# A vision tower on 8 cores: row softmax on queries' rows, values by image, and a new order of both attentions

### What is the reference?

```python
h = tok(x)                       # layernorm of 768 pixels, @ W_proj, layernorm, class token, + pos
# first attention: 16 heads, keys of 16, values of 64
q, k, v = l2norm(q), l2norm(k), l2norm(v)
aggr = square(relu(q @ k.T)) @ v
h = h + (tanh_norm(aggr) * tanh(silu(gates))) @ Wout
# experts: 2 shared, 16 routed, the 4 most probable with softmax weights
h = h + sum(gelu(ln(h) @ up[e]) * gate[e] @ down[e])
# second attention: 16 heads of 64, causal
q, k, v = ln(h) @ Wq, ln(h) @ Wk, ln(h) @ Wv
h = h + softmax(where(causal, -max, q @ k.T / 8)) @ v @ Wo + bo
# last layer, quantised per token and per channel
amax = max(abs(ln(h)), 1e-8); x_q = round(ln(h) / (amax / 127))
h = h + (x_q @ w_q.T) * x_scale * w_scale + bias
```

### Which lines change?

The two small loads on ScalarE's queue change places. The last layer's bias row is computed after the embedding. In the first attention the variance comes before the scores, the key and query lengths after the second half of the values; the first half of the mixing stands between the two halves of the gates; zero matmuls are added ahead of the projection and two taken away behind it. The routing weights are spread over the partitions with 4 wide matmuls from a tile that VectorE builds. In the second attention the values have the two images in separate matmuls and head pairs on the two partition halves; scores are computed once, by query rows; VectorE takes the row maximum, subtracts it, sums the exponentials and scales them; TensorE turns the weights and multiplies them with the values. The second image's values are made after the scores. The quantised last weights are turned after the second projection, and not ahead of the second attention. The floor of the step is a constant. Tiles, banks and semaphores follow from that.

```diff
-        plan_act = [("feature_par", par[:, :], d["feature_par"]), ("small", small[:, :], d["small"]),
-                    ("masks", masks[:, :, :], d["masks"])]
+        plan_act = [("small", small[:, :], d["small"]), ("feature_par", par[:, :], d["feature_par"]),
+                    ("masks", masks[:, :], d["masks"])]
...
 
             pe.wait_ge(on["warm_ready"], 1)
-            keep_clock(9, 7)
+            keep_clock(6, 3)
             loaded(pe, "small")
             pe.matmul(psum[:, 2, 0:DIM], pick[:, 0:1].to_broadcast([SMALL_ROWS, 128]), vals, start=True, stop=True)
             pe.matmul(psum[:, 2, DIM:], shift_rows, vals, start=True, stop=True).then_inc(on["rows_full"], 1)
-            pe.matmul(psum[:, 3, 0:DIM], pick[:, 2:3].to_broadcast([SMALL_ROWS, 128]), vals, start=True, stop=True
-                      ).then_inc(on["last_bias_full"], 1)
+            embedded = psum[:, 7, 0:DIM]
+            pe.matmul(embedded, bias_rows, vals, start=True, stop=False)
+            keep_clock(2, 3)
...
                         made.then_inc(on["patch_t_full"], 1)
-            keep_clock(3, 7)
-            embedded = psum[:, 7, 0:DIM]
-            pe.matmul(embedded, bias_rows, vals, start=True, stop=False)
+            keep_clock(2, 3)
...
-            keep_clock(9, 4)
+            pe.matmul(psum[:, 5, 0:DIM], pick[:, 2:3].to_broadcast([SMALL_ROWS, 128]), vals, start=True, stop=True
+                      ).then_inc(on["last_bias_full"], 1)
+            keep_clock(6, 3)
...
             values_rows(x_t[0], w_val, 5, 0, "v_full")
+            variance(0)
 
             pe.wait_ge(on["k_copied"], 1)
...
-            variance(0)
-            pe.wait_ge(on["qk_squared"], 2)
+            loaded(pe, "w_val1")
+            values_rows(x_t[0], w_val, 0, 1, "v_full")
             for m in range(4):
                 for t in range(2):
                     made = pe.matmul(norm_slot[SLOT * t:SLOT * t + SLOT, 8 * m:8 * m + 8],
                                      qk_sq[:, m, SLOT * t:SLOT * t + SLOT], of_head, start=True, stop=True,
                                      tile_position=(0, SLOT * t), skip_group_check=True)
             made.then_inc(on["norm_full"], 1)
-            loaded(pe, "w_val1")
-            values_rows(x_t[0], w_val, 7, 1, "v_full")
+            keep_clock(1, 7)
+            pe.wait_ge(on["qk_inverted"], 1)
             spread_rstd(0)
...
             pe.wait_ge(on["xs_ready"], 1)
-            pe.wait_ge(on["relu_done"], 2)
-            for n in range(2):
+
+            def gate(n, b):
+                pe.wait_ge(on["v_copied"], 2)
                 loaded(pe, f"w_gate{n}")
                 for p in range(HALF):
...
 
...
+            gate(0, 0)
             mix_values(0)
+            gate(1, 5)
             mix_lengths(0)
             mix_values(1)
+            keep_clock(2, 7)
             mix_lengths(1)
+            keep_clock(6, 7)
             spread_factors(0, 0)
             loaded(pe, "w_out0")
             project(0)
-            spread_factors(1, 1)
+            spread_factors(1, 5)
             project(1).then_inc(on["proj_full"], 1)
 
-            keep_clock(2, 0)
             residual_mean(1, "h_ready", 1)
             keep_clock(2, 0)
             pe.wait_ge(on["x_ready"], 2)
...
-            pe.wait_ge(on["routed_ready"], 1)
+            pe.wait_ge(on["route_diag_ready"], 1)
             pe.wait_ge(on["mix_gated"], 2)
-            for g in range(EXPERT_GROUPS):
-                for e in range(SHARED if g == 0 else 0, PER_GROUP):
-                    col = PER_GROUP * g + e - SHARED
-                    made = spread_heads(lambda t: route[:, col:col + 1], psum[:, 2 + g, e * ROWS:(e + 1) * ROWS], ident)
-                made.then_inc(on["route_bc_full"], 1)
+            pe.wait_ge(on["rstd_bc_copied"], 1)
+            for first, last, banks in ((0, 10, 3), (10, ROUTED, 5)):
+                for b in range(IMAGES):
+                    rows = slice(SLOT * b, SLOT * b + SEQ)
+                    made = pe.matmul(psum[:, banks + b, 0:(last - first) * SEQ], ones[rows, :],
+                                     route_diag[rows, first:last, :], start=True, stop=True,
+                                     tile_position=(SLOT * b, 0), skip_group_check=True)
+            made.then_inc(on["route_bc_full"], 1)
...
-            pe.wait_ge(on["w_quantised"], 1)
-            for k in range(KD):
-                for m in range(KD):
...
             pe.wait_ge(on["x_ready"], 3)
-            loaded(pe, "w_v10")
-            values_rows(x_t[2], w_v1, 0, 0, "v1_full")
+
+            def values1(b, bank):
+                for k in range(KD):
+                    for t in range(2):
+                        loaded(pe, f"w_v1{t}")
+                        made = pe.matmul(psum[SLOT * t:SLOT * t + SLOT, bank, :], x_t[2][:, k, SLOT * b:SLOT * b + SLOT],
+                                         w_v1[:, t, k, :], start=(k == 0), stop=(k == KD - 1),
+                                         tile_position=(0, SLOT * t), skip_group_check=True)
+                made.then_inc(on["v1_full"], 1)
...
+            def scores(u, banks):
+                for b in banks:
+                    pe.matmul(psum[:, b, 0:HALF * SEQ], ident_b[:, :],
+                              masks_b[:, :].unsqueeze(1).to_broadcast([128, HALF, SEQ]),
+                              start=True, stop=False, skip_group_check=True)
+                pe.wait_ge(on["q1_copied"], u + 1)
+                pe.wait_ge(on["k1_copied"], u + 1)
+                for p in range(HALF):
+                    for t in range(2):
+                        at = slice(SLOT * t, SLOT * t + SLOT)
...
+                            made = pe.matmul(psum[SLOT * b:SLOT * b + SEQ, banks[t], p * SEQ:(p + 1) * SEQ],
+                                             q1_t[at, HALF * u + p, cols], k1_t[at, HALF * u + p, cols],
+                                             start=False, stop=True, tile_position=(SLOT * t, SLOT * b),
+                                             skip_group_check=True)
+                made.then_inc(on["score1_full"], 1)
+
+            def turn_scores(u, bank):
+                pe.wait_ge(on["attn1_ready"], u + 1)
+                for p in range(HALF):
+                    made = pe.transpose(psum[:, bank, 128 * p:128 * (p + 1)], attn1[:, HALF * u + p, :], ident)
+                made.then_inc(on["attn1_t_full"], 1)
+
+            def mix_values1(u, banks):
...
+                    for b in range(IMAGES):
+                        for t in range(2):
+                            at = slice(SLOT * t, SLOT * t + SEQ)
+                            made = pe.matmul(psum[SLOT * t:SLOT * t + SLOT, banks[t], p * ROWS + SEQ * b:p * ROWS + SEQ * (b + 1)],
+                                             val1[at, b, (HALF * u + p) * DV:(HALF * u + p + 1) * DV],
+                                             attn1_t[at, HALF * u + p, SEQ * b:SEQ * (b + 1)], start=True, stop=True,
+                                             tile_position=(SLOT * t, SLOT * t), skip_group_check=True)
...
+            values1(0, 0)
             variance(2)
-            loaded(pe, "w_v11")
-            values_rows(x_t[2], w_v1, 1, 1, "v1_full")
...
+            queries_keys(w_q1, "w_q1", 0, 2, "q1_full")
+            queries_keys(w_k1, "w_k1", 0, 3, "k1_full")
             pe.wait_ge(on["masks_ready"], 1)
-            pe.wait_ge(on["v1_copied"], 2)
-            pe.wait_ge(on["q1_copied"], 2)
-            pe.wait_ge(on["k1_copied"], 1)
-            scores(0, (0, 1), 0, q1_t, k1_t, "score1_full")
-            pe.wait_ge(on["k1_copied"], 2)
-            scores(1, (4, 5), 0, q1_t, k1_t, "score1_full")
-            scores(0, (2, 3), 1, k1_t, q1_t, "score1_t_full")
-            shift(0, (2, 3))
-            scores(1, (0, 1), 1, k1_t, q1_t, "score1_t_full")
-            shift(1, (0, 1))
-            denominators(0)
-            mix_values1(0)
-            denominators(1)
-            mix_values1(1)
-            spread_inverse(0, 1)
-            loaded(pe, "w_out1")
...
-
-            spread_inverse(1, 0)
+            scores(0, (4, 5))
+            queries_keys(w_q1, "w_q1", 1, 2, "q1_full")
+            queries_keys(w_k1, "w_k1", 1, 3, "k1_full")
+            pe.wait_ge(on["v1_copied"], 1)
+            scores(1, (0, 1))
+            values1(1, 2)
+            turn_scores(0, 3)
+            mix_values1(0, (4, 5))
+            turn_scores(1, 6)
             project1(0)
+            mix_values1(1, (0, 1))
             project1(1).then_inc(on["acc_full"], 1)
 
-            keep_clock(10, 0)
+            pe.wait_ge(on["w_quantised"], 1)
...
+            made.then_inc(on["quant_w_full"], 1)
+            keep_clock(4, 1)
...
             half_gate(0)
+            square_mix(0)
+            whole_gate(0)
             half_gate(1)
-            whole_gate(0)
-            square_mix(0)
+            square_mix(1)
             whole_gate(1)
-            square_mix(1)
...
+            copy_values1(0, 0)
+            copy_queries(0)
```

(137 more changed lines are left out.)

251 lines of the change are left out of this document (103 added, 148 removed).

### Where does the old version spend its time?

One profiled execution on the slowest core, in us unless ns is written; L12 is line 12 of the kernel. 1 busy time (PEld: TensorE's weight loads), 2 busy tenths in 40 slices (PEclk: granted clock), 3 DMA queues, 4 the chain that ended last, 5 costly groups with the idle time before them and its releaser, 6 DMA issues.

```text
span 95.2 us, 3024 instructions; the slowest of 8 cores (90.8 to 95.2 us)
## 1 busy us (share of the span) xinstructions
PE 79.3 (83%) x1363; PEld 57.4 (60%) x1363; DVE 29.6 (31%) x106; ACT 19.5 (21%) x41; POOL 14.2 (15%) x34
## 2 busy tenths in 40 slices
PE   4927999977998754798969999999899979999930
PEld 1305538626456644687659999643697779956310
DVE  1360030243067744302336282200105100110861
ACT  1400530010455710000046610305030111100010
POOL 7220100021028464200120000012000000000300
PEclk9999999999999965556999999999999995559999
DMA  2899999999999999999300000000000000000001
GB/s 49 290 188 288 326 322 317 339 314 328 346 319 363 306 335 336 350 334 344 143 14 0 7 0 7 0 0 7 0 0 7 0 7 7 0 7 0 0 0 34
DMA packets 3712, 14.36 MB, mean 151 GB/s; under 512 B 684, under 2 KB 892, under 8 KB 3444
## 3 DMA queue, kind: packets, MB, share of 16 engines
q1 hardware_dynamic: 3348, 13.95, 45.0%
q10 hardware_dynamic: 352, 0.22, 1.0%
HBM read 14.08 MB, written 0.08 MB: 149 GB/s over the span
## 4 chain that ended last, share of the span: by engine, by line
PE 71%; DVE 9%; DMA 7%; issue 6%; POOL 2%; ACT 2%; ACTq 0%; POOLq 0%; DVEq 0%
PE bank L214 21%; PE bank L257 8%; DMA small<-small_dram 7%; PE bank L263 7%; PE bank L573 5%; PE bank L293 5%; PE bank L208 2%; PE bank L538 2%; PE bank L527 2%; PE bank L503 2%; PE bank L514 1%; PE bank L225 1%; PE bank L271 1%; PE bank L288 1%; POOL rstd L996 1%
## 5 line engine op out<-in xcount | busy, mean ns | idle before, releaser
L208 PE MATMUL bank<-warm 128*128 128x512 bf16 x37 | 11.7, 462 | 1.3 <-POOL warm L981 1.3
L208 PEld LDWEIGHTS bank<-warm 128*128 128x128 bf16 x37 | 3.8, 113 | 5.9 <-issue 2.2
L996 POOL TENSOR_TENSOR rstd<-var_eps,minus_half 128x1 f32<-128x1 f32 (+1 forms) x5 | 2.8, 559 | 18.6 <-DVE var_eps L735 18.6
L214 PE MATMUL bank<-mix_t,out_weights 128*64 128x74 f32 x64 | 4.0, 309 | 1.2 <-DVE mix_t L845 1.2
L1003 POOL TENSOR_TENSOR x_sq<-x_t 128x148 f32<-128x148 f32 x3 | 1.3, 433 | 23.5 <-DVE x_t L774 23.5
L214 PE MATMUL bank<-act_t,down_weights 128*64 128x74 f32 x144 | 4.8, 227 | 0.0
L214 PEld LDWEIGHTS bank<-act_t,down_weights 128*64 128x64 f32 x144 | 4.7, 136 | 0.0
L214 PEld LDWEIGHTS bank<-mix_t,out_weights 128*64 128x64 f32 x64 | 3.7, 208 | 1.6 <-issue 0.8
L573 PE MATMUL bank<-out_weights,mix_t 128*74 128x256 f32 x16 | 4.6, 451 | 0.0
L293 PE MATMUL bank<-patch_weights,patch_z 128*128 128x256 f32 x12 | 4.3, 534 | 0.0
L1026 POOL TENSOR_TENSOR deviation<-var_eps,half 74x1 f32<-74x1 f32 x1 | 0.5, 546 | 24.0 <-DVE var_eps L735 24.0
(11 more groups left out here) (181 smaller groups left out, 132.2 us busy)
## 6 DMA issues: line engine op xcount, KB each, us to landing
up_weights<-w_up_dram SPq DMA_DIRECT2D x3, 768.0 KB, 18.0
down_weights<-w_down_dram SPq DMA_DIRECT2D x3, 768.0 KB, 21.9
out_weights<-w_out_dram SPq DMA_DIRECT2D x2, 1024.0 KB, 18.8
value_weights<-w_val_dram SPq DMA_DIRECT2D x2, 512.0 KB, 11.3
gate_weights<-w_gate_dram SPq DMA_DIRECT2D x2, 512.0 KB, 13.0
v_weights<-w_v_dram SPq DMA_DIRECT2D x2, 512.0 KB, 22.9
q_weights<-w_q_dram SPq DMA_DIRECT2D x2, 512.0 KB, 23.0
k_weights<-w_k_dram SPq DMA_DIRECT2D x2, 512.0 KB, 21.0
```

What stands on the lines that cost most here:

```text
L208: pe.matmul(psum[:, b, :], warm[:, 0:128], warm[:, :], start=True, stop=True)
L214: made = pe.matmul(to[SLOT * t:SLOT * t + SLOT], w[:, SLOT * t:SLOT * t + SLOT], x, start=first and n == 0 and fresh, stop=last and n == l ...
L996: pool.tensor_tensor(rstd[n][0:count, :], var_eps[n][0:count, :], minus_half[0:count, 0:1], ALU.pow).then_inc(on["rstd_ready"], 1)
```

### How fast was the old version?

| | |
|---|---|
| time, median of 3 runs | 97.54 us (97.34 to 97.64) |
| profiled execution: its own time / span of its slowest core | 97.09 us / 95.2 us |
| spans of the 8 cores | 90.8 to 95.2 us |
| busy in the span: TensorE, VectorE, ScalarE, GpSimd | 83%, 31%, 21%, 15% |
| mean granted TensorE clock, this core | 0.910 of full |
| the chain that ended last, by engine | PE 71%, DVE 9%, DMA 7%, issue 6% |
| first embedding matmul with `patch_weights` (L293) starts | 14.09 us |
| `x_t` of the first attention is ready, L214 starts | 22.50 us |
| its projection ends, `keep_clock` starts | 45.03 us |
| experts end | 59.91 us |
| second attention: first `v_weights` matmul starts | 61.89 us |
| its projection ends | 88.05 us |

### Faster or slower?

The kernel now needs 9.3% less time.

The kernel takes 88.47 us (median of 4 runs, 88.11 to 88.87) against 97.53 us before (4 runs beside it): a ratio of 0.9074, 95% interval 0.902 to 0.9128. The forecast was 84.0 us, 81.2 to 87.5: the direction holds, the size was too large by 4.5 us. The profiled execution took 88.58 us, with a span of 86.0 us on its slowest core; the eight spans are 83.8 to 86.0 us. Intervals leave out executions in a slower state of the chip (one die over 1% longer at a lower clock, or over 1.5% above the kernel's fastest), though the medians given hold every execution.

The account below looks back on a forecast made before the run. TensorE was taken to bound the kernel nearly everywhere (71% of the chain that ended last). Terms -3.3, -2.7, -0.5, -1.0 and -6.5 sum to -14.0, giving 83.5; 0.5 added for clock loss makes 84.0 us, range 81.2 to 87.5.

Parts of the forecast that it names:

- Second attention: Second attention: scores computed once, softmax passes on VectorE, second image's values moved; laid out at 19.5 us against 26.2, -6.5 us.
- First attention: First attention: VectorE step +0.8, last stretch at full clock -3.0, two zero matmuls fewer behind it -0.5; net -2.7 us.
- Start: Opening loads: `small` ahead of `feature_par`, turned patches become the limit, embedding begins near 10.8 us and not 14.1; -3.3 us.
- Experts: Experts: spreading falls from 2.05 us to about 1.0, VectorE's first product no longer overlaps, +0.5; net -0.5 us.
- Last weights: Turning the last weights leaves the path and hides behind the projection under VectorE's 2.7 us of statistics; -1.0 us.
- Clock: Whole kernel: 0.5 us added to the forecast time for some clock lost in new VectorE waits.
- The strongest way to the other side: Both attentions and experts: serial softmax idles TensorE, clock falls to its lower level, eating all 14 us; 98.5 us.

Follow-up runs that it names:

- run 237: Not a run label: on the slowest core of the kernel before, TensorE "had run 237 matmul records" at clock 1.00, busy 4.90 of 5.14 us.

### Why the kernel gained 9 us and not 14

Main cause. The measured gain is 9.1 us (97.53 to 88.47), and its largest part is the clock: TensorE no longer falls to its lower level of 1.2 GHz in either attention.

- **Second attention, the clock: 3.0 us.** From its first queries to the end of its projection the old form took 18.5 to 21.0 us on the 23 of 24 cores whose clock fell (8 cores in each of three kernels), and 17.05 us on the one that kept it. The new form takes 17.04 to 17.16 us on every core, all at clock 1.00. On the slowest cores that is 20.12 against 17.15 us.
- **Second attention, the form: 1.7 us.** The second image's values, 1.9 us, no longer stand ahead of the queries, which come after 4.36 us and not 6.08. They are now inside the later stretch, which is no longer than the old one at full clock, since other matmuls have left it.
- **First attention, the clock: 2.3 us.** Its end went from 7.47 us at a mean clock of 0.54 to 5.20 us at 1.00. Against that stands 1.0 us for the new order ahead of it.
- **Start: 2.1 us on the slowest core.** The small table is loaded first, and less stands in front of the embedding.

The rest, 0.1 to 0.6 us a stage, adds up to another 1.2 us. The runs bear the parts out. With the old second attention put back the kernel took 92.86 us (+4.4). With the two tables in the old order it took 90.08 (+1.6). With the zero matmuls of the first attention taken out it took 89.09 to 90.69 (+0.6 to +2.2), and on all eight cores its last stretch took 6.36 to 6.95 us and not 5.2. That the old second attention takes 17.05 us at full clock rests on one core. The other 23 agree with it: the lower the mean clock, the longer the same instructions. On the slowest core of before the clock stood at 0.50 for 6.5 us. By an estimate from that, with every matmul taking up to twice as long, the stretch grows by at most 3.25 us; it was 3.1 us above 17.05. Why the new form keeps its clock is not shown.

Point by point:

- **Second attention, forecast -6.5, measured -4.7 (26.20 to 21.51 us).** This is the step that failed most. The forecast laid out the new form at 19.5 us (26.2 less 19.5 is 6.7, not 6.5), and it took 2.0 us more. The largest term that it lacked was the mixing of weights and values, for which it names no price: 1.13 and 1.08 us a half, against 0.67 in the old form at full clock. In the new form both images' products of a head go to the same tile, and only two of four tiles work. With the second image moved to the other two tiles the mixing took 0.67 us a half, and the stretch from queries to projection 16.2 us and not 17.05. The projection took 3.85 us in two halves and not 3.4, and the turning 1.2 and not 1. The rest is waits: TensorE stands 2.0 us for the copies of the keys, the turned weights and the mixing, where it stood 0.6 in the old form at full clock. Nor is a removed matmul simply time gained. At full clock the removed ones (second scores, shift, denominators, spread inverses) were about 5.6 us, but values, turning and dearer mixing put a little over 4 us in their place, and TensorE's busy time fell only from 16.4 to 15.0 us. The fallen clock had made the old form look longer.
- **Start, forecast -3.3, measured -2.1 on the slowest core and -3.4 in the median.** The forecast expected the turned patches to be the limit, but it took the feature table to be early enough behind the small one. It was not: on the slowest core that table took 9.0 us where it had taken 3.3, and the turning of the patches waited for it until 10.25 us. The time is that of the slowest core, so the median's gain didn't count in full.
- **First attention, forecast -2.7 with two zeros taken out behind it; measured -1.3 for the stage (22.53 to 21.28 us) and -0.15 for the zeros.** The clock came back as foreseen, but that was worth 2.3 us and not 3.0. The forecast took 6.25 us of busy time down to 3.4, in proportion to the clock; it went to 3.98. The 1.2 us of waits in the stretch stayed. The cost of the new order was 1.0 and not 0.8. The two zeros were priced at 0.5 us as if the next matmul could start; it waits for VectorE's residual sum (0.32 us) instead.
- **Experts, forecast -0.5, measured +0.1.** Four wide matmuls took 1.22 us where the many small ones had taken 2.05, near the 1.0 foreseen. VectorE's first product and its handover came behind them for 0.6 us, near the 0.5 foreseen. What the forecast lacked is that the down matmuls took 5.01 us and not 4.64; why is not shown.
- **Last weights, forecast -1.0, measured -0.6.** Matmuls of 1.04 us left a place where TensorE now waits 0.4 us for VectorE's sum.
- **Clock, 0.5 us set aside.** In both attentions it wasn't needed. The slowest core did lose the clock at the start, while it waited for the feature table, but no cost can be read: its twelve embedding matmuls took 3.97 us, those of the seven cores at clock 1.00 took 3.8 to 5.05. The strongest way to the other side was a serial softmax that idles TensorE until the clock falls, given as all 14 us lost and a time of 98.5 (14 us lost would give 97.5). It didn't come. TensorE was busy for 15.15 of 17.15 us, because the second half's queries and keys and the second image's values cover most of VectorE's passes.

What held the clock is measured for the first attention. With its zeros gone, the clock fell on all eight cores. With eight such zeros added to the kernel before, nothing was gained (98.33 us, ratio 1.0104, interval 0.9999 to 1.021). There TensorE's clock had fallen on seven of eight cores before the last six zeros came. They took 2.35 to 2.74 us in front of the factors, and 1.47 us on the core that had kept its clock, and the median core reached its factors 1.7 us later. The rest of the new order is not proven to be needed: with the zeros kept and the old order put back the kernel took 89.40 us, an interval that overlaps with the new one's.

### What carries over to other kernels?

Before pricing removed matmuls, ask at which clock they ran. Here the stretches behind the queries looked 3 us apart in two forms of a stage and were equal at full clock, where the new one also did 1.9 us of other work. Price what comes in their place tile by tile: the same products cost 1.13 us on two tiles and 0.67 on four. A matmul taken out in front of a wait for another engine is worth what is left after that wait, not its own length. Zeros held a clock that was still up; where it had already fallen, they delayed what came behind them by 1.2 us and more.

### What was not expected of the hardware?

- The busy share of TensorE does not tell where its clock falls. In the kernel before, slowest core, it had run 237 matmul records of mostly 37 columns at clock 1.00, busy 4.90 of 5.14 us. It then stood for 0.65 us in the middle of a group, with nothing that released it, and at 78.5 us the clock fell to 0.50. The two stretches, and the chain at the fall:

```profile
72.28:77.42 5.14, 4.90 (x237) 4.03 (x240) 1.40 (x3) 0.83 (x2) 0.00 (x0) 1.00 0.03 6
77.42:83.50 6.08, 5.43 (x130) 5.00 (x130) 0.88 (x3) 0.84 (x2) 0.00 (x0) 0.59 0.01 3
```

```profile
77.42 0.59 PE bank L538 x29
78.00 0.65 issue
78.65 0.43 PE bank L538 x3
```

  Every core with the old form stood like this once or twice, for 0.2 to 1.2 us. The clock fell within such a stand or up to 2.8 us behind one, but the one core that kept it had stood for 0.50 us as well. So the stands may have a part in it, but alone they don't tell the fall either. The Trainium skill, page "TensorE: Matmul & The Clock Gate", Part 1, says that a clock gate is set by how busy the engine has been. These traces don't show that by their records: the old form lost its clock on 23 of 24 cores with TensorE busy for over nine tenths of the stretch, and the new form kept it on all eight with 15.0 of 17.05 us.
- The same program on eight cores doesn't lose the clock alike: the old second attention had mean clocks of 0.83, 0.91 and once 1.00, and its length went with them from 21.0 to 17.05 us.
- Two tables of under 100 KB, issued 0.4 us apart on one queue beside large loads, landed after 3.3 and 6.6 us in one order and after 9.0 and 4.0 us in the other, on the slowest cores. Over all eight the second table took 5.7 to 6.6 us and 6.6 to 9.0 us.
- TensorE stood up to 2.01 us inside a group of matmuls, with no releaser in the trace, where the first attention had ended early. Its cause is open.
